# DLRM tower on one core: six selected tables in arrival order, two quads of tile 1 transposed in the head, an eighth field fetched by SyncE

**Profile.** One profiled execution on the slowest core, in us unless ns is written; L12 is line 12 of the kernel. 1 busy time (PEld: TensorE's weight loads), 2 busy tenths in 40 slices (PEclk: granted clock), 3 DMA queues, 4 the chain that ended last, 5 costly groups with the idle time before them and its releaser, 6 DMA issues.

```text
span 558.9 us, 19488 instructions
## 1 busy us (share of the span) xinstructions
PE 515.1 (92%) x7276; PEld 494.5 (88%) x7276; DVE 376.2 (67%) x814; ACT 285.1 (51%) x427; POOL 400.5 (72%) x421
## 2 busy tenths in 40 slices
PE   0497899999999999999999999999999999999687
PEld 0397799999999999999999998989989999999686
DVE  1368777857776767867766776857668577766643
ACT  0578656534664364644653464633655246644642
POOL 6777577777777777777777777777777777777700
PEclk9998899999999999999999999999999999999999
DMA  7999443444433444344433444434444444334300
GB/s 166 269 267 299 112 125 109 117 118 120 128 111 111 139 119 119 116 115 119 126 109 116 134 114 123 113 115 129 120 117 117 118 120 129 110 110 120 110 24 1
DMA packets 37908, 70.62 MB, mean 126 GB/s; under 512 B 13831, under 2 KB 21022, under 8 KB 37814
## 3 DMA queue, kind: packets, MB, share of 16 engines
q0 software_dynamic: 19920, 54.42, 34.1%
q1 hardware_dynamic: 12250, 9.83, 7.1%
q10 hardware_dynamic: 5644, 5.12, 3.4%
HBM read 69.33 MB, written 0.01 MB: 124 GB/s over the span
## 4 chain that ended last, share of the span: by engine, by line
PE 47%; POOL 25%; issue 12%; SPq 9%; ACT 3%; DMA 3%; DVE 2%; DVEq 0%
POOL rows L366 25%; PE sel_ps L474 17%; PE gram_ps L413 10%; PE tr_ps L380 8%; SPq L343 7%; PE gram_ps L435 4%; SPq L338 2%; PE gram_ps L445 2%; DMA rows<-in_tbl,ids_sb 2%; DVE sel_low L674 1%; ACT gram_ps L852 1%; ACT sel_high L847 1%; PE gram_ps L453 1%; PE gram_ps L424 1%; PE sel_ps L413 1%
## 5 line engine op out<-in xcount | busy, mean ns | idle before, releaser
L366 POOL DMA_INDIRECT rows<-in_tbl,ids_sb x415 | 399.8, 963 | 131.1 <-issue 121.7
L474 PE MATMUL sel_ps<-onehot,sel_high 125*128 125x256 f32 x720 | 184.1, 294 | 3.8 <-DVE onehot L691 2.7
L474 PE MATMUL sel_ps<-onehot,sel_low 125*128 125x256 f32 x720 | 178.7, 287 | 0.0
L594 ACT COPY emb_t<-tr_ps 128x512 f32<-128x512 f32 (+2 forms) x112 | 122.8, 1100 | 84.2 <-PE tr_ps L380 82.3
L474 PEld LDWEIGHTS sel_ps<-onehot,sel_high 125*128 125x128 f32 x720 | 140.6, 195 | 7.3 <-issue 6.3
L474 PEld LDWEIGHTS sel_ps<-onehot,sel_low 125*128 125x128 f32 x720 | 140.8, 196 | 0.0
L594 DVE COPY emb_t<-tr_ps 128x512 f32<-128x512 f32 (+2 forms) x112 | 119.5, 1071 | 29.7 <-PE tr_ps L380 27.8
L380 PE MATMUL tr_ps<-ident,rows 128*128 128x128 f32 x830 | 114.7, 279 | 25.0 <-DMA rows<-in_tbl,ids_sb 25.0
L413 PEld LDWEIGHTS gram_ps<-emb_t 128*64 128x64 f32 x3840 | 116.9, 139 | 12.1 <-issue 9.7
L413 PE MATMUL gram_ps<-emb_t 128*64 128x62 f32 x3840 | 121.8, 224 | 5.4 <-DVE sel_low L674 4.3
L691 DVE TENSOR_SCALAR onehot<-sel_ids,row_numbers 125x256 fp32r<-125x256 int32 x328 | 100.5, 369 | 36.2 <-PE sel_ps L474 20.5
(11 more groups left out here) (51 smaller groups left out, 178.4 us busy)
## 6 DMA issues: line engine op xcount, KB each, us to landing
fetched<-in_tbl SPq DMA_DIRECT2D x896, 1.0 KB
rows<-in_tbl,ids_sb POOLq DMA_INDIRECT x415
sel_raw<-in_tbl SPq DMA_DIRECT2D x6, 896.0 KB
sel_ids<-in_ids_by_field ACTq DMA_DIRECT2D x39, 128.0 KB
w_sb<-in_W_top SPq DMA_DIRECT2D x1, 1024.0 KB
sel_raw<-in_tbl SPq DMA_DIRECT2D x6, 104.0 KB
dots_t<-in_ids_by_field SPq DMA_DIRECT2D x4, 128.0 KB, 14.1
w_sb<-in_W_top SPq DMA_DIRECT2D x1, 512.0 KB
```

What stands on the lines that cost most here:

```text
L366: pool.indirect_dma_start(out=rows[:, slot, :], out_offset=None, in_=tables[f], in_offset=bass.IndirectOffsetOnAxis(ap=ids_sb[:, t, f:f + ...
L474: last = nc.tensor.matmul(sel_ps[j % 2][:, h, :], table[:, i, c, h * P:(h + 1) * P], onehot[:, c, :], start=(h == c == 0 and table is sel_ ...
L594: copy(emb_t[t % PAIR][:, h, :, first:first + count].rearrange("p (g s) f -> p f s g", s=QUAD), tr_ps[h][g % 2][:, 0:count, :].rearrange(" ...
```

**Starting point.**

| what | before |
|---|---|
| median of three runs | 562.78 us |
| profiled execution: time, span | 560.64 us, 558.9 us |
| TensorE matmuls busy | 515.1 us (92%) |
| VectorE, ScalarE, GpSimd busy | 376.2, 285.1, 400.5 us |
| GpSimd's gathers (L366) | 415, 963 ns each, 131.1 us idle before them |
| mean granted TensorE clock | 0.991 |
| TensorE busy from 42 to 56 us, from 56 to 70 us (clock 0.88 in both) | 10.50 us, 11.59 us |
| SyncE's loads of ids (L338) | 112, the first at 62.3 us, the last at 530.9 us |
| TensorE busy from 100 to 500 us | 395.69 of 400 us |

**Task.**

```python
e = jnp.stack([tbl_0[ids[:, 0]], ..., tbl_31[ids[:, 31]]], axis=1)   # 2048 x 32 fields x 256, f32
iu, ju = jnp.triu_indices(32, k=1)
z = jnp.einsum('bnd,bmd->bnm', e, e)[:, iu, ju]                      # 496 dots of fields for each sample
h = jnp.concatenate([z, dense_ctx], axis=1)                          # 2048 x 512
h = jnp.maximum(h @ W_top1 + b_top1, 0.0)                            # 512 x 512
h = jnp.maximum(h @ W_top2 + b_top2, 0.0)                            # 512 x 256
y = h @ W_top3                                                       # 2048 x 1
```

**Modification.** Four things. The jobs of a pair of tiles run in the order 2, 3, 4, 5, 0, 1 of the tables, which is the order in which the tables arrive. Only the four tables of the head's jobs are split there, half by half, each half between the halves of a one-hot; the last two are split in period 1, each in one VectorE instruction that reads SBUF, with no copy to PSUM. The first two quads of tile 1 are transposed and copied in the head, after the fourth job. SyncE reads 32 ids at a time and fetches a field in tiles 3, 5, 6, 8, 10, 12, 14 and 15, so that GpSimd has one gather less.

```diff
 SPLIT_PIECES = 4
-FETCHED = (3, 5, 7, 9, 11, 13, 15)
-IDS_AT_ONCE = 8
+FETCHED = (3, 5, 6, 8, 10, 12, 14, 15)
+IDS_AT_ONCE = 32
 SELECT_AFTER = (2, 3, 5, 6)
+AHEAD_FIRST = 2
...
+    job_order = list(range(GATHERED[0], n_sel)) + list(range(GATHERED[0]))
+    def own_jobs(p):
+        return [(p, i) for i in job_order if i >= GATHERED[p]]
     def jobs(t):
         p = (t + 1) // PAIR
         if p >= tiles // PAIR:
             return []
-        own = [(p, i) for i in range(GATHERED[p], n_sel)]
+        own = own_jobs(p)
         return own if t == 0 else own[:EARLY] if t % PAIR else own[EARLY:]
     jobs_before = [sum(n_sel - GATHERED[q] for q in range(p)) for p in range(tiles // PAIR + 1)]
     def job_number(p, i):
-        return jobs_before[p] + i - GATHERED[p]
+        return jobs_before[p] + own_jobs(p).index((p, i))
...
         g = t * quads + at + (t > 1)
-        return g if g < len(every_quad) else None
+        return g if g < len(every_quad) and not (t == 1 and at < AHEAD_FIRST) else None
...
     piece_cols = SELECT_CHUNKS * width // SPLIT_PIECES
-    two_bank_tables = n_sel - 2
-    def split_bank(at, piece):
-        return piece % 2 if at < two_bank_tables else 1
-    def pieces_before(at, piece):
-        q = at * SPLIT_PIECES + piece
-        return q - 1 if at < two_bank_tables else q
-    all_jobs = [(p, i) for p in range(tiles // PAIR) for i in range(GATHERED[p], n_sel)]
+    head_tables = n_sel - GATHERED[0]
+    half_pieces = SPLIT_PIECES // 2
+    all_jobs = [job for p in range(tiles // PAIR) for job in own_jobs(p)]
...
                 if t == 0 and fill < 2:
-                    pe.wait_ge(pieces_split, (n_sel if fill else two_bank_tables) * SPLIT_PIECES)
+                    pe.wait_ge(pieces_split, head_tables * SPLIT_PIECES)
                 if t == last_tile:
...
                 j = job_number(p, i)
+                if p == 0:
+                    pe.wait_ge(tables_high, table_place(i) * 2 + half + 1)
+                    pe.wait_ge(pieces_split, table_place(i) * SPLIT_PIECES + (half + 1) * half_pieces)
+                elif p == 1 and i < GATHERED[0]:
+                    pe.wait_ge(tables_high, (table_place(i) + 1) * 2)
+                    pe.wait_ge(tables_split, table_place(i) - head_tables + 1)
                 if half == 0:
-                    if i < GATHERED[0] or p == 0:
-                        pe.wait_ge(tables_high, table_place(i) + 1)
-                        pe.wait_ge(pieces_split, (table_place(i) + 1) * SPLIT_PIECES)
                     for u in range(PAIR):
...
                         select(first_jobs[SELECT_AFTER.index(g)], half)
+            for g in range(quads, quads + AHEAD_FIRST):
+                for h in range(D_HALVES):
+                    transpose(g, h)
             for t in range(1, last_tile, PAIR):
...
-            def split_table(at):
+            def split_half(at, half):
                 n = (at + GATHERED[0]) % n_sel
                 low = sel_low[:, n].rearrange("p c w -> p (c w)")
-                for piece in range(SPLIT_PIECES):
+                for piece in range(half * half_pieces, (half + 1) * half_pieces):
                     own = slice(piece * piece_cols, (piece + 1) * piece_cols)
                     dve.wait_ge(piece_high, at * SPLIT_PIECES + piece + 1)
                     nc.vector.tensor_tensor(low[:, own], sel_raw[:, n, own],
-                                            gram_ps[split_bank(at, piece)][0:select_rows, 0:piece_cols], ALU.subtract
+                                            gram_ps[piece % 2][0:select_rows, 0:piece_cols], ALU.subtract
                                             ).then_inc(pieces_split, 1)
+            def split_table(at):
+                n = (at + GATHERED[0]) % n_sel
+                dve.wait_ge(tables_high, (at + 1) * 2)
+                nc.vector.tensor_tensor(sel_low[:, n].rearrange("p c w -> p (c w)"), sel_raw[:, n, :],
+                                        sel_high[:, n].rearrange("p c w -> p (c w)").bitcast(f32), ALU.subtract
+                                        ).then_inc(tables_split, 1)
...
                 emb(0)
+                if t == 1:
+                    split_table(head_tables)
                 build_onehot(early[1], 0)
                 build_onehot(early[1], 1)
                 emb(1)
+                if t == 1:
+                    split_table(head_tables + 1)
                 dots_copy(dve, 0, copy, t - 1, 1)
...
             first_jobs = jobs(0) + jobs(1)[:1]
+            def table_and_rows(at):
+                if at:
+                    build_onehot(first_jobs[at], 0)
+                split_half(at, 0)
+                if at:
+                    build_onehot(first_jobs[at], 1)
+                split_half(at, 1)
             for half in range(2):
                 build_onehot(first_jobs[0], half)
             emb_copy(dve, 0, copy, 0)
             emb_copy(dve, 0, copy, 1)
-            split_table(0)
+            table_and_rows(0)
             emb_copy(dve, 0, copy, 2)
-            split_table(1)
-            for half in range(2):
-                build_onehot(first_jobs[1], half)
+            table_and_rows(1)
             emb_copy(dve, 0, copy, 3)
-            split_table(2)
-            for half in range(2):
-                build_onehot(first_jobs[2], half)
+            table_and_rows(2)
             emb_copy(dve, 0, copy, 4)
             emb_copy(dve, 0, copy, 5)
-            split_table(3)
-            for half in range(2):
-                build_onehot(first_jobs[3], half)
+            table_and_rows(3)
             emb_copy(dve, 0, copy, 6)
-            split_table(4)
-            for half in range(2):
-                build_onehot(first_jobs[4], half)
-            for at in range(5, n_sel):
-                split_table(at)
+            build_onehot(first_jobs[4], 0)
+            emb_copy(dve, 0, copy, quads)
+            build_onehot(first_jobs[4], 1)
+            for g in range(quads + 1, quads + AHEAD_FIRST):
+                emb_copy(dve, 0, copy, g)
             dve.wait_ge(weights_loaded, 5 * DMA)
...
+            def high_half(at, half):
+                n = (at + GATHERED[0]) % n_sel
+                if half == 0:
+                    act.wait_ge(tables_loaded[n], 2 * DMA)
+                high = sel_high[:, n].rearrange("p c w -> p (c w)")
+                own = slice(half * half_pieces * piece_cols, (half + 1) * half_pieces * piece_cols)
+                copy(high[:, own], sel_raw[:, n, own]).then_inc(tables_high, 1)
+                if at >= head_tables:
+                    return
+                act.wait_ge(tables_high, at * 2 + half + 1)
+                for piece in range(half * half_pieces, (half + 1) * half_pieces):
+                    own = slice(piece * piece_cols, (piece + 1) * piece_cols)
+                    wait(act, pieces_split, at * SPLIT_PIECES + piece - 1)
+                    copy(gram_ps[piece % 2][0:select_rows, 0:piece_cols],
+                         high[:, own].bitcast(f32)).then_inc(piece_high, 1)
             def high_table(at):
-                n = (at + GATHERED[0]) % n_sel
-                act.wait_ge(tables_loaded[n], 2 * DMA)
-                high = sel_high[:, n].rearrange("p c w -> p (c w)")
-                copy(high, sel_raw[:, n, :]).then_inc(tables_high, 1)
-                act.wait_ge(tables_high, at + 1)
-                for piece in range(SPLIT_PIECES):
-                    own = slice(piece * piece_cols, (piece + 1) * piece_cols)
-                    wait(act, pieces_split, pieces_before(at, piece))
-                    copy(gram_ps[split_bank(at, piece)][0:select_rows, 0:piece_cols],
-                         high[:, own].bitcast(f32)).then_inc(piece_high, 1)
+                for half in range(2):
+                    high_half(at, half)
...
                 emb(0)
+                if t == 1:
+                    high_table(head_tables)
                 dots_copy(act, 1, copy, t - 1, 0)
                 emb(1)
+                if t == 1:
+                    high_table(head_tables + 1)
                 dots_copy(act, 1, copy, t - 1, 1)
...
             emb_copy(act, 1, copy, 6)
-            high_table(4)
             copy_selected(0, first_jobs[3])
-            for at in range(5, n_sel):
-                high_table(at)
+            for g in range(quads, quads + AHEAD_FIRST):
+                emb_copy(act, 1, copy, g)
             act.wait_ge(weights_loaded, 5 * DMA)
```

More of the change, by code:

```diff
@@ L262, in build @@
         pieces_split = sem("pieces_split")
+        tables_split = sem("tables_split")
         first_ids_loaded = [sem(f"first_ids_loaded{j}") for j in range(len(jobs(0)))]
```

**Effect.** New time over old: 1.0538, so slower.

The changed kernel takes 593.1 us (median of six runs, 591.6 to 594.15) against 562.96 us (561.66 to 566.84) before: a ratio of 1.0538, 95% interval 1.0502 to 1.0573. The profiled executions have spans of 592.3 and 558.9 us, 33.4 us apart.

What follows compares the result with a forecast made beforehand. TensorE, with 395.69 us of work in 400, was to set the time if GpSimd kept up, with SyncE's fetches out of the chain. 562.8 less 5.1 and less 0.3 for the last wait was given as 557.3 us, range 554.0 to 561.0.

Steps and rivals of the forecast that it cites:

- the price of a load of eight: In SyncE's fetches, one load would serve 32 ids for about 0.8 us, the time seen for eight ids.
- eight fields took 453 us: In SyncE's fetches, a field takes 57 us, not 66, so the fetches end ten us earlier and leave the chain.
- The term that was mis-sized: SyncE's time for eight fetched fields: 453 us, with about 0.8 us for a load of 32 ids.
- the 0.42 us of SyncE's instructions for each row: In SyncE's fetches, eight ids take 4.14 us, of which the load is 0.80, so a row is 0.417 us.
- The rival with its price: SyncE's load costs per id, 3.2 us for 32; last fetch near 594 us, kernel near 620; chance of slower 0.07.
- The head: Before period 1, TensorE gains 5.6 us from idle time, clock and earlier job starts, about 5.1 us after the charge for splits.
- the charge of 0.5 us: In period 1, the cost of two table splits moved there, which two copies of quads have left: 0.5 us.
- GpSimd's gain: In GpSimd's gathers, 5 to 6 us from fewer waits for freed slots and one gather less.
- waits for freed slots: GpSimd waited 8.1 us for slots; quads transposed ahead in the head give back 3.0 us and one or two more.
- the saved gather: In GpSimd's gathers, one gather less gives 1.26 us.
- a shift of TensorE: Over the kernel, TensorE has 395.69 us of work in 400, so an earlier start carries through if GpSimd keeps up.
- less 0.3: At the end of the kernel, 0.3 us taken off for the last wait.

**Why the prediction was wrong.**

**The main cause: SyncE can't fetch eight fields in time.** The forecast had SyncE read 32 ids in one load at the price of a load of eight, 0.8 us, so a field of 128 rows took 57 us, eight fields took 453 us, and the fetches left the critical path. This is the step that failed. Measured, a load of 32 ids takes 2.23 us, a batch of 32 rows 15.65 us, a field 62.6 us and eight fields 501 us. From the first load at 63.9 us the last row is issued at 564.0; TensorE needs it at 535.6 and waits 29.7 us. Between 63.9 and 535.6 us SyncE can fetch about 471.7 / 0.489 = 965 rows, and the eighth field makes 1024. With seven fields and the rest of the change left as it is, the kernel took 560.5 us, not 593.1; with the eight fields and the loads of 32 put into the old kernel alone it took 598.6 us. That settles the cause from both sides.

**The term that was mis-sized.** The error is 501 - 453 = 48 us, and 32 x (2.225 - 0.8) = 46 us of it is the load. The remaining 2 us are SyncE's 1.9 us of waits for TensorE; the 0.42 us of SyncE's instructions for each row was read rightly. A straight line through 0.81 us for eight and 2.23 us for 32 gives 0.34 us a load and about 59 ns for each id; no third size was run. The trace of before had loads of one size only; nothing in it said how the 0.8 us split into a fixed part and a part for each id, and the forecast took all of it as fixed. The Trainium skill, in "DMA: Bandwidth & Descriptors", section "Latency and other measured facts", gives a tensor_load a floor of about 600 ns and speaks of amortizing it. No load in these traces went below that (the shortest took 714 ns), but a floor is not the price: 32 ids took 2.75 times the time of eight, so by that line batching amortizes only the 0.34 us.

**The rival with its price.** The forecast named this very way to the slow side and put it near 620 us, with a load that costs wholly per id (3.2 us for 32), and a chance of 7% for any slowdown. The measured 2.23 us lay between, and on the losing side, because the break-even was so near. TensorE comes to the last field 471.7 us after the first load; eight fields have 32 batches, so each may take 14.7 us, and with 13.4 us for the rows a load may take 1.3 us. The forecast asked only whether 0.8 or 3.2 us was right and not where the line ran; 7% for nearly everything above 1.3 us had no row behind it.

**The head: right in direction, too large in size.** The forecast was 5.1 us less, from splits taken out of TensorE's way in the head. The two waits of 3.58 and 0.72 us did go, and TensorE reached its third gram 5.3 us earlier in the changed kernel and 5.0 us earlier in the one with seven fetched fields. The step that failed here is the charge of 0.5 us for the two splits moved to period 1, TensorE's work on tile 1. VectorE does them there in 2.3 us each, TensorE waits 2.2 us for its copies with seven fields (1.2 and 3.4 us in the changed kernel's profile), and its lead at period 2, its work on tile 2, is down to 2.6 us with seven fields and to nothing in the changed kernel's profile. No run leaves the splits out of period 1, so that they cause the wait is read from VectorE's timeline and not tested. I had blamed VectorE and ScalarE standing idle for the weights until 61 or 62 us; with those waits moved behind the splits the kernel with seven fields took 559.9 us and not 560.5, less than the runs can tell apart, though its profile had a second gram 1.1 us later. So this is at most a part of it, and the rest stays open. In time, the kernel with seven fields is 3.8 us faster than the one before (interval 2.5 to 5.0 us), and in that is the 1 us of fetch wait that loads of 32 ids remove.

**GpSimd's gain.** The forecast gave GpSimd 5 to 6 us, from waits for freed slots and one gather less. With seven fields those waits fell from 8.1 to 1.8 us, but most were no longer than the 0.3 us between any two gathers, and the last gather began only 2.6 us earlier (528.7 us, not 531.3). In the changed kernel, with 414 gathers for 415, it began at 528.3 us. That is 3.0 us at most, and with the waits for the weights moved it began at 531.3 us again, so one profile does not fix it; what the saved gather is worth alone was not tried. Nor does a shift of TensorE simply carry through to the end: of a 4.0 us wait in tile 6 of the changed kernel only 0.5 us was left in tile 15.

**The sum.** By its own terms, 562.8 less 5.1 and less 0.3 is 557.4 us, not 557.3. The 464 us for the seven fields of before goes by 4.14 us for eight rows; the mean was 4.22 us, and they took about 472 us. Both are small beside the 48 us.

**A late wait costs more than itself.** Of the 33.4 us between the two profiled spans, 28.6 us are the longer wait for the last fetched field and 0.5 us a later arrival at it. The other 4.3 us come after the wait, in TensorE's last stretch: the granted clock was 0.55 over the gap and 0.81 over the stretch behind it, before 1.00, and the first grams took 6.28 us where they had taken 3.95.

**What to carry to other kernels.**

Before an engine that issues a small DMA for each row gets more work, write its budget down: time to the last deadline, divided by the batches, against the price of a batch. If the remaining slack is a few per cent, the size of one term decides, and a term seen at one size only must be priced at both ends, fixed and in proportion, with the break-even between them beside it. And where three engines run at nearly one pace, as TensorE, GpSimd and SyncE do here, ask of each gain and each shift of work how much slack the other two have: 5 us at TensorE's third gram came to under 4 us at the end, and one gather taken from GpSimd cost SyncE more than it had.

**What the runs showed of the hardware.**

A load of ids into SyncE's registers took 0.81 us for eight and 2.23 us for 32, the same in all traces; a line through the two gives 0.34 us and 59 ns for each id. A row fetched by register took SyncE 0.42 us, of which the DMA instruction itself is 225 ns. The start of SyncE's fetches lay between 62.3 and 68.6 us in the profiled executions; in the two where it began 4.7 us apart and its last row came last, the ends were 4.5 us apart. The same head took TensorE to period 2 at 89.98 us in one profile and at 87.43 and 87.21 us in two others, with a granted clock of 0.88 from 70 to 84 us in the first and 1.00 in the second: a gain of 2 us in the head can't be judged from one profile.
